# A gated cross-attention and expert block: another order of the pairs' work in the steady steps, and a head written by hand

### What is the reference?

```python
# attention: 16 heads of 16 channels; q from layernorm(x), k and v from ctx
q = split(layernorm(x) @ wq.T + bq) * SCALE
k = split(ctx @ wk.T + bk);  v = split(ctx @ wv.T + bv)
attn = softmax(where(valid, q @ k.T, neg_inf))
x = x + tanh(g_xattn) * ((attn @ v) @ wo.T + bo)
# experts: 8 of them, the best two by the router's softmax are kept
n = layernorm(x)
probs = softmax(n @ gate_w.T)
expert_out = silu(einsum('nh,edh->ned', n, expert_w) + expert_b)
mixed = sum of the top two expert_out, each times its prob
x = x + tanh(g_ffn) * (mixed @ combine_w.T)
```

### Which lines change?

Every engine's step is reordered. Row by row of PSUM banks: `O_PROJ` moves from bank 3 to 4, `MIX_T` from 4 to 3, `ROW_BANK` from 3, 3 to 3, 4, and the banks of scores, transposed scores and expert units are dealt out anew. Output projection, residual and second statistics of a pair go from the end of its third step to its fourth, `scores_T` 3 and expert unit 5 move over the border of a step too, and `values` one step later. On ScalarE the step has six fetches of a table in place of eight. `STAGES` is 8 for SyncE alone in effect: its loads and stores get other lags; no engine's arithmetic uses a stage beyond `p[5]`.

The head is no longer a step of its own with the first pair in it, but a list by hand: x is loaded first, `bv`, `bo` and the gates no longer hold back the first `keys_out`, the early preparation of weights alternates with the first pair's transposes and projections, and the expert weights, `WO`, `WC` and the gate weights are loaded after the first queries are stacked. VectorE subtracts the experts' last column in `prepare_late` and not after step 0. The experts' biases are loaded as 16 rows and transposed by TensorE in place of loads of single columns.

```diff
-        STAGES = 6
+        STAGES = 8
...
-        O_PROJ = 3
+        O_PROJ = 4
...
-        MIX_T = 4
+        MIX_T = 3
...
-        S_BANK = [1, 0, 2, 1, 1, 0, 1, 0]
-        T_BANK = [0, 1, 0, 1, 1, 0, 1, 2]
-        E_BANK = [5, 2, 6, 5, 2, 6, 5, 6]
+        S_BANK = [1, 2, 0, 1, 0, 2, 0, 1]
+        T_BANK = [2, 0, 0, 1, 0, 1, 0, 1]
+        E_BANK = [5, 6, 2, 6, 5, 2, 6, 5]
...
-        ROW_BANK = [3, 3]
+        ROW_BANK = [3, 4]
+        C_T0, X_T0, KEYS0, QUERIES0 = 3, 4, 5, 6
...
 # SyncE
+            sp.dma_start(x_in[:], x_pairs[0]).then_inc(x_loaded, 16)
             sp.dma_start(cst[:], consts).then_inc(ld_consts, 16)
             load_weights(WK)
             sp.dma_start(c_in[:], c_pairs[0]).then_inc(c_loaded, 16)
-            sp.dma_start(x_in[:], x_pairs[0]).then_inc(x_loaded, 16)
...
                 stack(QS[b], q_part, (0, 0, 0, 1, 1, 2), q_stacked)
+                if p == 0:
+                    load_late()
...
 # TensorE, ahead of the steps
+            prepare_first(0)
+            transpose_context(0)
+            prepare_first(1)
+            transpose_xn(0)
+            keys(0)
+            prepare_first(2)
+            queries(0)
+            pe.wait_ge(k32_ready, 1)
+            pe.wait_ge(q32_ready, 1)
             step(0, 0)
...
 # TensorE, prepare_late
-                pe.wait_ge(ew_biased, 1)
                 pe.wait_ge(consts_ready, 2)
-                pe.wait_ge(max_ready, 3)
+                pe.wait_ge(ld_rest, 16)
+                pe.wait_ge(q32_ready, 2)
+                nc.tensor.transpose(banks[PREP_BANK[len(LATE)]][:, 0:2 * NE], eb_rows[:], ident[0:2 * NE, 0:2 * NE]
+                                    ).then_inc(eb_transposed, 1)
                 for n in range(N_LATE):
+                    if n == len(LATE):
+                        pe.wait_ge(ew_biased, 1)
...
 # ScalarE, ahead of the steps
-            prepare_early()
+            act.wait_ge(gates_ready, 1)
+            high_part(0)
+            context_hi(0)
+            norm_1(0)
+            high_part(1)
+            xn_hi(0)
+            keys_out(0)
+            high_part(2)
+            queries_out(0)
+            residual_gates()
...
 # VectorE, ahead of the steps
-            prepare_early()
-            step(0, 0)
-            shift_gate()
-            shift_experts()
-            for i in range(1, LATE_STEP):
+            statistics_1(0)
+            v.memset(vz[:], 0.0)
+            low_first(0)
+            context_lo(0)
+            low_first(1)
+            scale_query_bias()
+            xn_lo(0)
+            low_first(2)
+            v.memset(KS[0][PARTS:P], 1.0)
+            constants()
+            for i in range(0, LATE_STEP):
```

More of the change, by code:

```diff
@@ L314, in flamingo_block, with first @@
         N_LATE = len(LATE) + NE
-        N_SECOND = 16 * 6
+        N_SECOND = 16 * 2
+        def first(p, bank, bank_of_first):
+            return banks[bank_of_first if p == 0 else bank]
         block = ctx.enter_context(nc.Block())
@@ L347, in _, with load_late @@
                          ).then_inc(ld_second, 16)
[L348 to L357, removed]
+            def load_late():
+                sp.wait_ge(w_cleared, 1)
+                sp.dma_start(w_nat[0:NE, 5, 0, :], L0_ffn_gate_w).then_inc(ld_gate, 16)
+                load_weights(WO)
+                load_weights(WC)
+                sp.dma_start(eb_rows[:], L0_ffn_expert_b.rearrange("e (a p) -> (e a) p", p=P)).then_inc(ld_rest, 16)
+                for e in range(NE):
+                    sp.dma_start(w_nat[:, 6 + e], L0_ffn_expert_w[e].rearrange("(a p) c -> p a c", p=P)
+                                 ).then_inc(ld_experts, 16)
             def load_x(p):
@@ L405, in step @@
                 half = halves(r)
[L406 to L410, removed]
-                if on[2]:
-                    stack_maxima(p[2], 1, half[2])
-                if on[1]:
[L414 to L419, removed]
+                if on[4]:
+                    load_residual(p[4])
+                if on[2]:
+                    load_x(p[2])
+                if on[4]:
+                    stack_maxima(p[4], 0, half[4])
+                if on[3]:
+                    stack_keys(p[3], half[3])
+                if on[4]:
+                    stack_maxima(p[4], 1, half[4])
+                if on[3]:
+                    stack_queries(p[3], half[3])
+                if on[7]:
+                    store(p[7])
+                if on[1]:
+                    load_context(p[1])
             step(0, 0)
@@ L521, in _, with prepare_first @@
             pe.wait_ge(ld_consts, 16)
-            for n, m in enumerate(EARLY):
+            def prepare_first(n):
+                m = EARLY[n]
                 pe.wait_ge(ld_w[m], 32 if m < 2 else 16)
@@ L539, in transpose_context @@
                 pe.wait_ge(c_loaded, 16 * p + 16)
-                transpose4(banks[C_T], c_in, ct_done)
+                transpose4(first(p, C_T, C_T0), c_in, ct_done)
             def keys(p):
@@ L545, in keys @@
                 pe.wait_ge(cTl_ready, p + 1)
-                project_T(banks[KEYS], WK, cT_hi, cT_lo, k_done)
+                project_T(first(p, KEYS, KEYS0), WK, cT_hi, cT_lo, k_done)
             def values(p):
@@ L555, in transpose_xn @@
                 pe.wait_ge(xn_ready, p + 1)
-                transpose4(banks[X_T], xn, xt_done)
+                transpose4(first(p, X_T, X_T0), xn, xt_done)
             def queries(p):
@@ L561, in queries @@
                 pe.wait_ge(xTl_ready, p + 1)
-                project_T(banks[QUERIES], WQ, xT_hi, xT_lo, q_done)
+                project_T(first(p, QUERIES, QUERIES0), WQ, xT_hi, xT_lo, q_done)
             def transpose_xn2(p):
@@ L615, in step @@
                 half = halves(r)
[L616 to L629, removed]
+                if on[0] and p[0] > 0:
+                    turn((mTl_ready, p[4] - 1, 1, 1), (q32_ready, p[0] - 1, 1, 1), (xTl_ready, p[0] - 1, 1, 1),
+                         (row_ready, p[1] - 1, 2, 1), (k32_ready, p[0] - 1, 1, 1), (cTl_ready, p[0] - 1, 1, 1))
@@ L639, in step @@
-                    scores_T(p[2], 7, half[2])
+                    turn((max_ready, p[1] - 1, 8, 8), (exp_ready, p[2] - 1, 8, 8), (exp_ready, p[2] - 1, 8, 6),
+                         (max_ready, p[1] - 1, 8, 4), (max_ready, p[1] - 1, 8, 1), (exp_ready, p[2] - 1, 8, 4))
+                    scores_T(p[2], 3, half[2])
+                    turn((exp_ready, p[1] - 1, 8, 3), (exp_ready, p[1] - 1, 8, 2), (max_ready, p[1] - 1, 8, 7),
+                         (exp_ready, p[2] - 1, 8, 7), (max_ready, p[1] - 1, 8, 5), (max_ready, p[1] - 1, 8, 3),
+                         (exp_ready, p[2] - 1, 8, 5))
@@ new lines, in step @@
+                    scores_T(p[2], 4, half[2])
+                if on[3]:
+                    turn((y_ready, p[4] - 1, 1, 1), (row_ready, p[1] - 1, 2, 2), (v_ready, p[1] - 1, 2, 2),
+                         (x1_ready, p[3] - 1, 1, 1))
+                    output_projection(p[3])
+                if on[4]:
+                    turn((acc_step, p[3] - 1, 16, 8), (exp_ready, p[1] - 1, 8, 1), (max_ready, p[1] - 1, 8, 6),
+                         (rsub_ready, p[3] - 1, 1, 1), (x2l_ready, p[3] - 1, 1, 1), (max_ready, p[1] - 1, 8, 2),
+                         (acc_step, p[4] - 1, 16, 12))
+                    expert_unit(p[4], 5)
@@ L640, in step @@
+                if on[1]:
+                    turn((x1_ready, p[3], 1, 1), (y_ready, p[4] - 1, 1, 1), (row_ready, p[1] - 1, 2, 2),
+                         (v_ready, p[1] - 1, 2, 2))
+                    values(p[1])
                 if on[4]:
@@ L666, in step @@
                     scores(p[1], 3, half[1])
+                if on[3]:
+                    turn((max_ready, p[1], 8, 2), (acc_step, p[4], 16, 12), (acc_step, p[3] - 1, 16, 8),
+                         (exp_ready, p[1] - 1, 8, 1), (max_ready, p[1] - 1, 8, 6), (rsub_ready, p[3] - 1, 1, 1),
+                         (x2l_ready, p[3] - 1, 1, 1))
+                    transpose_xn2(p[3])
+                if on[2]:
+                    turn((o_ready, p[2] - 1, 2, 2), (o_ready, p[2] - 1, 2, 1))
+                    times_v(p[2], 0)
@@ new lines, in step @@
+                if on[1]:
+                    turn((max_ready, p[1], 8, 3), (exp_ready, p[2], 8, 5), (exp_ready, p[1] - 1, 8, 3),
+                         (exp_ready, p[1] - 1, 8, 2), (max_ready, p[1] - 1, 8, 7), (exp_ready, p[2] - 1, 8, 7),
+                         (max_ready, p[1] - 1, 8, 5))
+                    scores(p[1], 4, half[1])
+                if on[2]:
+                    turn((max_ready, p[1], 8, 4), (max_ready, p[1], 8, 1), (exp_ready, p[2], 8, 4),
+                         (max_ready, p[1] - 1, 8, 8), (exp_ready, p[2] - 1, 8, 8), (exp_ready, p[2] - 1, 8, 6))
+                    scores_T(p[2], 5, half[2])
@@ new lines, in step @@
+                if on[1]:
+                    turn((k32_ready, p[0], 1, 1), (cTl_ready, p[0], 1, 1), (mTl_ready, p[4] - 1, 1, 1),
```

(206 more changed lines are left out.)

234 lines of the change are left out of this document (57 added, 177 removed).

### What does the profiler show before the change?

The page is one execution under the profiler, slowest core; times in us unless marked ns, Lnnn a source line. Parts: engine busy times, 40 slices in busy tenths (PEclk is TensorE's granted clock), DMA queues, the critical chain, the costliest instruction groups (busy, mean ns, idle before and its releaser), DMA issues.

```text
span 1065.1 us, 31485 instructions
## 1 busy us (share of the span) xinstructions
PE 994.8 (93%) x10558; PEld 822.7 (77%) x10558; DVE 854.8 (80%) x3539; ACT 887.9 (83%) x1647; POOL 577.7 (54%) x1029
## 2 busy tenths in 40 slices
PE   4486999999999999999999999999999999999976
PEld 3365888888888888888888888888888888888755
DVE  6565888888888888888888888888888888888864
ACT  2153988888899888888998888889988888898876
POOL 2355655665565556655655566556655665655310
PEclk9598999999999999999999999999999999999998
DMA  6556555453455654544565545345555444454000
GB/s 166 79 87 90 91 101 98 78 85 70 81 96 102 101 94 83 77 75 81 98 101 101 95 81 77 73 81 100 101 101 95 80 76 76 80 101 81 22 11 20
DMA packets 101552, 90.18 MB, mean 85 GB/s; under 512 B 15880, under 2 KB 101392, under 8 KB 101392
## 3 DMA queue, kind: packets, MB, share of 16 engines
q1 hardware_dynamic: 101392, 88.18, 47.5%
HBM read 28.89 MB, written 8.39 MB: 35 GB/s over the span
## 4 chain that ended last, share of the span: by engine, by line
PE 48%; ACT 34%; issue 9%; DVE 5%; DMA 2%; SPq 2%; POOL 1%; ACTq 0%; DVEq 0%; POOLq 0%
PE bank L510 20%; PE bank L452 9%; ACT L907 7%; ACT L904 6%; ACT eT_own L799 6%; PE bank L443 5%; ACT xn L792 4%; ACT bank L824 4%; PE bank L434 4%; PE bank L482 2%; PE bank L466 2%; PE bank L498 2%; PE bank L572 2%; DVE x2T_lo L989 2%; ACT k L869 2%
## 5 line engine op out<-in xcount | busy, mean ns | idle before, releaser
L1087 DVE CUSTOM_DVE_ANT_0 unused<-bank,cst 128x128 f32<-128x128 f32 x1024 | 228.2, 286 | 25.9 <-PE bank L466 25.0
L510 PE MATMUL bank<-ew_hi,x2T_hi 128*128 128x512 f32 x512 | 211.1, 412 | 3.5 <-DVE mix L1115 3.5
L510 PE MATMUL bank<-ew_lo,x2T_hi 128*128 128x512 f32 x512 | 202.6, 396 | 0.0
L510 PE MATMUL bank<-ew_hi,x2T_lo 128*128 128x512 f32 x512 | 202.6, 396 | 0.0
L1115 DVE SCALAR_TENSOR_TENSOR mix<-bank,w_tok,mix 128x256 f32<-128x256 f32 x448 | 186.5, 475 | 19.3 <-ACT bank L824 19.3
L907 ACT ACT_TABLE_LOAD x128 | 164.2, 1283 | 2.2
L904 ACT ACT_TABLE_LOAD x128 | 164.2, 1283 | 2.2
L824 ACT ACTIVATE bank<-bank 128x512 f32<-128x512 f32 x256 | 148.7, 582 | 1.7 <-PE bank L510 0.9
L1096 DVE RECIPROCAL inv_sum<-bank 128x256 f32<-128x256 f32 x64 | 111.1, 1736 | 8.2 <-PE bank L498 8.1
L510 PEld LDWEIGHTS bank<-ew_hi,x2T_lo 128*128 128x128 f32 x512 | 96.4, 188 | 23.2
L510 PEld LDWEIGHTS bank<-ew_hi,x2T_hi 128*128 128x128 f32 x512 | 96.7, 189 | 20.2 <-DVE mix L1115 5.1
(11 more groups left out here) (143 smaller groups left out, 2439.9 us busy)
## 6 DMA issues: line engine op xcount, KB each, us to landing
KS<-k_part SPq DMA_DIRECT2D x192, 128.0 KB, 4.5
QS<-q_part SPq DMA_DIRECT2D x192, 128.0 KB, 4.6
c_in<-in_ctx_dram SPq DMA_DIRECT2D x32, 256.0 KB, 5.4
x_in<-in_x_dram SPq DMA_DIRECT2D x32, 256.0 KB, 5.6
x_res<-in_x_dram SPq DMA_DIRECT2D x32, 256.0 KB, 5.3
out_dram<-y SPq DMA_DIRECT2D x32, 256.0 KB, 2.3
w_nat<-in_L_ffn_expert_w_dram SPq DMA_DIRECT2D x8, 256.0 KB, 5.3
QS<-max_row SPq DMA_DIRECT2D x128, 4.0 KB, 1.8
```

The lines of the kernel that those rows point to most:

```text
L510: last = mm(bank[:, :], l, r, start=n == 0, stop=n == len(terms) - 1)
L1087: last = v.tensor_tensor_reduce(unused[:, u % 2, g, :], bank[:, g * P:(g + 1) * P], causal, -1.0, 3.4e38, ALU.add, ALU.min, accum_out=neg_ ...
```

### How fast was the old version?

| what | us |
|---|---|
| median of 3 runs | 1069.37 |
| the profiled execution's own time | 1066.81 |
| its span | 1065.1 |
| TensorE (PE) busy | 994.8 |
| ScalarE (ACT) busy | 887.9 |
| of it ACT table loads, 256 | 328.4 |
| VectorE (DVE) busy | 854.8 |
| GpSimd (POOL) busy | 577.7 |
| PE busy in 280 to 440 us | 158.56 of 160 |
| PE busy in 1000 to 1065 us | 47.74 of 65 |
| HBM read and written | 28.89 and 8.39 MB |

### Did it help?

The edit saved 2.9% of the run time.

The kernel after takes 1038.42 us (median of 4 runs, 1038.32 to 1039.08) beside 1069.11 us for the kernel before: a ratio of 0.9711, 95% interval 0.9694 to 0.9728, or about 31 us less. The kernel before has a fourth run here, so its median is 0.3 us under that of the first three. The profiled executions took 1038.38 and 1066.81 us, with spans of 1036.6 and 1065.1 us: that of the kernel before was 2.3 us quicker than its median, so the spans lie 28.5 us apart.

The account below looks back on a forecast made before the run. The prediction took the steady part as bound by TensorE, with idle time in the head, and summed 1069 - 3 (steady) - 13 (head) + 1 (drain) = 1054 us, 8 in 10 between 1040 and 1069.

Parts of the forecast that it names:

- No order can win more there than the idle that is left: Steady part: TensorE busy 158.56 of 160 us, so a new order wins at most about 8 us; 3 us credited.
- Fewer table loads win nothing beside a full TensorE: ScalarE, every step: eight table loads become six, 82 us less in all, but only TensorE's small idle can shrink.
- The head wins 13 us: Kernel's start: bo_row no longer waited for, 4 us; first queries stacked earlier, 4 us; x and ctx transposed earlier, 5 us.
- The drain loses 1 us: Kernel's end: output projection and one expert unit move behind the step's border, fewer table loads shorten ScalarE's part; 1 us lost.
- The way to the slower side: Steady steps: TensorE waits 0.8 us more in each of 32 for a bank, 26 us, giving 1081 us; slower 0.11.

### Why was the prediction right in direction and too small?

Forecast were 1054 us, 1040 to 1069, and a faster kernel; measured were 1038.42 us, so the direction held and the gain was twice what was forecast, just outside the range.

The main cause of the measured outcome is the steady steps on TensorE: their new order took away time between matmuls, and most of that time had counted as busy. From the first to the last pair's x2T_lo (the low half of the router's input, which VectorE writes once for each pair) it takes 909.8 us in place of 929.9, 20.1 of the 28.5 us between the profiled spans. In the middle steps a step fell from 30.46 to 29.78 us, and 0.52 of these 0.68 us lie around the router's matmuls. These have 32 weight columns. The old order put them between groups with 128 columns, after a wait for x2T_lo; the new one puts them between the transposed row maxima and times_v (attention weights times values), which also have 32 columns, and late enough to find x2T_lo ready. Of the 0.52 us, 0.29 was idle in that wait; 0.14 us behind the router (0.310 to 0.170 us from start to start) and 0.09 us ahead of it never showed as idle. Over the whole step idle time fell by 0.22 us only; 0.46 us came out of busy time.

A step now has 10 changes between the two widths in place of 14. An estimate worked out from the traces (the time from start to start at a border, and in the run behind it, beyond what the same kind takes in the middle of its own run) gives about 2.4 us a step for the 14, 0.29 us of idle at the router within it, and about 1.4 us for the 10; the two borders inside the router's new run take 0.17 us, and all other borders rose from about 0.4 to 0.5 us.

- *"No order can win more there than the idle that is left", credited with 3 us.* This is the step that failed; measured were 20 us. TensorE's busy share of 99% was taken as a bound on what an order can win. But the profile models where a matmul ends, and these lengths overlap the gap to the next one, so the 0.31 us between the router and the transposes behind it counted as busy. Two small matmuls that cut the router's new run at both ends cost 0.40 us a step at that spot without any wait for another engine, and 0.07 to 0.11 us where all neighbours have 128 columns; the kernels took 1046.96 and 1042.58 us, beside 1038.42 us without them. The sentence did name the exception, waits hidden in the modelled times, and gave it no price.
- *Fewer table loads win nothing beside a full TensorE.* Right for the old order: with six loads in place of eight, nothing moved and two of the eight units of exponentials computed by Silu, ScalarE was busy 130.76 us in place of 144.64 us of 160, and the time stayed at 1068.66 beside 1067.81 us. But a full TensorE doesn't make loads free everywhere: the new order with one more pair of loads ahead of the reading of the row maxima took 1091.81 us, since TensorE then waited up to 1.0 us a step for the bank that this reading frees.
- *The head wins 13 us: 4 by no longer waiting for the output bias (bo_row), 4 by stacking the first queries ahead of the expert weights, 5 by earlier transposes.* Right in kind, mis-sized by 3 us: the new head with the old steps took 10.0 us less, 1057.79 us, and the first pair came 8.9 us earlier. In the kernel after, ScalarE reads out the first keys 5.7 us earlier (at 13.80 in place of 19.48 us), and the stacking of the queries is issued 7.3 us earlier, but from there to the first scores it takes 10.3 us in place of 11.1: the stacking's own part was 0.8 us and not 4. TensorE still waits 14.2 us for it.
- *The drain loses 1 us.* It kept its length: 30.3 us from the last pair's x2T_lo to the end, 29.9 us before.
- *The way to the slower side, 0.8 us of new waits in each step.* It did not come in the kernel as built, but it is what the added pair of loads brought about.

What stays open is how the steady gain divides in time. That changes of width cost time is shown by the cut against the same two matmuls elsewhere: 8.5 and 4.2 us more than the kernel after. That their removal won the time in the old order is read from the trace, where they are 0.23 of the 0.52 us around the router; an old order with only the router's neighbours changed was not tried. What the wait for x2T_lo alone is worth isn't shown either: in the old order with the router moved behind the transposes of the mixture the wait was gone, but 0.24 us a step of waiting for another bank came in its place, the neighbours still had 128 columns, and the time fell by 0.12% only.

The Trainium skill says in "TensorEngine Tiling (Array Packing)", section "Tiling Modes", that changing the tiling mode, and not just the tile, drains TensorE. The traces are in line with it: beyond a matmul's own slot, a change costs 0.09 us from transposes into times_v, 0.18 us from times_v into transposes and 0.27 us from the router into them. Whether a drain is what takes this time no row shows.

### What carries over to other kernels?

A matmul engine that is 99% busy by modelled lengths can still hold time that another order wins: here the step became 2.2% shorter, and idle time was only a third of what was won. Take the starts, group the matmuls by kind, and compare the step from start to start at each border with that inside a run. Try matmuls of the same weight width side by side, and let a group whose input comes late stand where the input is already there. Before a cut in another engine's work is credited, ask which result TensorE waits for right behind it: two table loads a step, 2.97 us on ScalarE with their small activations, were worth nothing in the old order and cost 53 us at one place in the new one.

### What did the runs show of the hardware that was not expected?

The cost of a change of width is lopsided. Into 32 columns, in the kernel before, times_v starts 0.20 us after the last transpose, where transposes follow each other at 0.109 us: 0.09 us more, and as much behind bf16 scores (0.149 against 0.056 us). Out of them it is 0.18 us behind times_v (0.20 against 0.027 us) and 0.27 us behind the router (0.31 against 0.037 us), the same 0.31 us whether transposes of the mixture, transposes of xn or a matmul of 32 bf16 columns came next. A table load and its small activation took 1283 + 203 ns; in the kernel before, four loads of one kind had 0.07 us of idle ahead of them in a step and their small activations 0.05 us.
